# Memory attention's first three batches combined on VectorE, and unread products on TensorE in its first two steps

### What is the reference?

```python
x = x + decoder_layer(layernorm(x), ctx)          # x: 8 batches of 256 rows of 256
# top-2 experts: y = sum over k of expert_weight[k] * expert_output[chosen k]
x = x + experts(layernorm(x))
# memory attention
q = layernorm(x)
qp = q @ Wq.T
idx = argmax(qp @ ctx.T, axis=-1)                 # best context row for every position
mk, mv = split(ctx[idx] @ Wkv.T)
out = softmax(heads(qp) @ mk.T / 4) @ mv          # 16 heads of 16
x = x + out @ Wc.T
# mixture of 16 routed and 2 shared linear experts
u = layernorm(x)
x = x + u + routed(u) + shared(u)
```

### Which lines change?

For batches 0 to 2 ScalarE no longer weighs the gathered expert outputs, and GpSimd no longer adds them. VectorE does both in one fused operation for each of four tiles (`combine`), at step t for batch t+4, just ahead of that batch's statistics. Batch 3 is weighed in parts 6 and 7 of its step; batches 3 to 7 are still added by GpSimd. TensorE gets 64, 9 and 9 products of constant operands in step -3, and 14, 9, 9 and 4 in step -2, into a bank that is not in use yet and whose result nobody reads. The transposition of the keys of batches 0 and 1 moves from part 5 to part 7 of its step.

```diff
--- before.py
+++ after.py
@@ -853,6 +853,7 @@
 
         LEAD, TAIL = 6, 2
         STEPS = range(-LEAD, BATCHES + TAIL)
+        EARLY = 3
 
         def within(n):
             return 0 <= n < BATCHES
@@ -869,7 +870,7 @@
                 for kind, n, at in ((TURN, made, 2), (QUERY, made, 4), (BEST, made, 6)):
                     if p == at and within(n):
                         near[kind, n] = len(near)
-                if p == 5 and within(new) and not within(t):
+                if p == 7 and within(new) and not within(t):
                     far[KEYS, 0, new] = len(far)
                 for kind, k, n, at in ((PV, 3, old, 0), (TOP, 1, t, 1), (OUT, 0, old, 2), (PV, 0, t, 3), (TOP, 0, nxt, 4),
                                        (PV, 1, t, 5), (OUT, 1, old, 6), (PV, 2, t, 7)):
@@ -910,7 +911,7 @@
         Q_ROWS = (HI, LO, HI)
 
         x_loaded, ctx_loaded = ring(sem, "x_loaded", n=BATCHES), ring(sem, "ctx_loaded", n=BATCHES)
-        y_loaded, weighed, added = ring(sem, "y_loaded"), sem("weighed"), sem("added")
+        y_loaded, weighed, added, combined = ring(sem, "y_loaded"), sem("weighed"), sem("added"), sem("combined")
         stats_done, aggregated, var_done, rstd_done, h_normed = (sem(n) for n in (
             "stats_done", "aggregated", "var_done", "rstd_done", "h_normed"))
         near_filled, near_emptied, far_filled, far_emptied = (sem(n) for n in ("near_filled", "near_emptied", "far_filled", "far_emptied"))
@@ -929,7 +930,7 @@
             return far_emptied, far[OUT, 1, n] + 1
 
         def sums_done(n):
-            return added, 2 * n + 2
+            return (combined, 2 * n + 2) if n < EARLY else (added, 2 * (n - EARLY) + 2)
 
         LAST = BATCHES - 1
         flat = "p a b -> p (a b)"
@@ -1109,6 +1110,11 @@
                         mm = nc.tensor.transpose(to[:, gr, :], o_t[n % 2][:, gr, k * P:(k + 1) * P], c.ident[:, :])
                     mm.then_inc(far_filled, 1)
 
+                def run_idle(count):
+                    for _ in range(count):
+                        nc.tensor.matmul(ps_t[1][:, 1, 0:D], wq_hl[:, HI, 0, 0:P], wq_hl[:, HI, 0, :], start=True, stop=True)
+
+                IDLE = {(-3, 2): 64, (-3, 4): 9, (-3, 6): 9, (-2, 2): 14, (-2, 4): 9, (-2, 6): 9, (-2, 7): 4}
                 first, rest = mix_tensor(pe)
                 for t in STEPS:
                     nxt, new, made, old = t + 1, t + 2, t + 3, t - 1
@@ -1127,14 +1133,15 @@
                             values(t, (p - 3) // 2)
                         if p == 4 and within(nxt):
                             turn_maxima(nxt, 0)
-                        if p == 5 and within(new) and not within(t):
-                            turn_keys(new)
+                        run_idle(IDLE.get((t, p), 0))
                         if p == 2 and within(made):
                             turn_rows(made)
                         if p == 4 and within(made):
                             project(made)
                         if p == 6 and within(made):
                             score_rows(made)
+                        if p == 7 and within(new) and not within(t):
+                            turn_keys(new)
                         if t == LAST:
                             first(p)
                 rest()
@@ -1179,7 +1186,10 @@
                         act.wait_ge(t_filled, PAIRS * (n - K_ST + 1))
                     nc.scalar.copy(k_st[n % K_ST][:, :], ps_keys).then_inc(far_emptied, 1)
 
-                WEIGHED = {1: (0, 0), 3: (0, 1), 6: (1, 0), 7: (1, 1)}
+                def weighed_at(p, n):
+                    if n == EARLY:
+                        return {6: ((0, 0), (0, 1)), 7: ((1, 0), (1, 1))}.get(p, ())
+                    return {1: ((0, 0),), 3: ((0, 1),), 6: ((1, 0),), 7: ((1, 1),)}.get(p, ())
 
                 def weigh(n, k, j):
                     if k == 0 and j == 0:
@@ -1201,14 +1211,15 @@
                             copy_outputs(t, (p - 3) // 2)
                         if p == 4 and within(nxt):
                             copy_maxima(nxt, 0)
-                        if p == 5 and within(new) and not within(t):
-                            copy_keys(new)
                         if p == 2 and within(made):
                             rows_high(made)
                         if p == 4 and within(made):
                             queries_high(made)
-                        if p in WEIGHED and within(mixed):
-                            weigh(mixed, *WEIGHED[p])
+                        if p == 7 and within(new) and not within(t):
+                            copy_keys(new)
+                        if EARLY <= mixed < BATCHES:
+                            for k, j in weighed_at(p, mixed):
+                                weigh(mixed, k, j)
                         if t == LAST:
                             first(p)
                 rest()
@@ -1262,8 +1273,20 @@
                     nc.vector.tensor_tensor(att[:, n, k, :, :], ps_outs[:, :, 0:HD],
                                             recip[:, :].unsqueeze(2).to_broadcast([P, HEADS, HD]), ALU.mult).then_inc(far_emptied, 1)
 
+                def combine(n):
+                    dve.wait_ge(x_loaded[n], 16)
+                    dve.wait_ge(y_loaded[n % 2], 16 * 2 * TT * (n // 2 + 1))
+                    for k in range(2):
+                        if k:
+                            dve.wait_ge(combined, 2 * n + 1)
+                        for j in range(TT):
+                            ins = nc.vector.scalar_tensor_tensor(sums[:, n, j, :], y[n % 2][:, k, j, :],
+                                                                 weights[:, k, n * TT + j:n * TT + j + 1], sums[:, n, j, :],
+                                                                 ALU.mult, ALU.add)
+                        ins.then_inc(combined, 1)
+
                 def statistics(n):
-                    dve.wait_ge(added, 2 * n + 2)
+                    dve.wait_ge(*sums_done(n))
                     for k in range(TT):
                         ins = nc.vector.bn_stats(stats[:, k, :], sums[:, n, k, :])
                     ins.then_inc(stats_done, 1)
@@ -1297,6 +1320,8 @@
                             queries_low(made)
                         if p == 7 and within(made):
                             best_row_of(made)
+                        if p == 4 and 0 <= summed < EARLY:
+                            combine(summed)
                         if p == 4 and within(summed):
                             statistics(summed)
                         if p in (2, 6) and within(old):
@@ -1326,7 +1351,7 @@
 
                 def gather_outputs(n):
                     if n >= 2:
-                        pool.wait_ge(added, 2 * (n - 1))
+                        pool.wait_ge(*sums_done(n - 2))
                     for k in range(2):
                         for j in range(TT):
                             at = n * TT + j
@@ -1336,9 +1361,9 @@
                 def add_outputs(n):
                     pool.wait_ge(x_loaded[n], 16)
                     for k in range(2):
-                        pool.wait_ge(weighed, 2 * TT * n + TT * (k + 1))
+                        pool.wait_ge(weighed, 2 * TT * (n - EARLY) + TT * (k + 1))
                         if k:
-                            pool.wait_ge(added, 2 * n + 1)
+                            pool.wait_ge(added, 2 * (n - EARLY) + 1)
                         nc.gpsimd.tensor_tensor(sums[:, n, :, :], sums[:, n, :, :], y[n % 2][:, k, :, :], ALU.add).then_inc(added, 1)
 
                 def root(n):
@@ -1362,7 +1387,7 @@
                         gather_outputs(drawn)
                     if within(summed) and t >= -2:
                         root(summed)
-                    if within(mixed):
+                    if EARLY <= mixed < BATCHES:
                         add_outputs(mixed)
                     if t == LAST:
                         first()
```

### What did one profiled run look like?

How to read it: one execution, slowest core, us unless ns; L and a number is a source line. 1 busy time by engine, 2 the same in 40 slices (tenths; PEclk the granted TensorE clock), 3 DMA queues, 4 the chain that set the end, 5 groups by cost and what they waited for, 6 DMA issues and landing times. The chain is left out here.

```text
span 1258.2 us, 26393 instructions
## 1 busy us (share of the span) xinstructions
PE 1047.9 (83%) x9394; PEld 733.3 (58%) x9394; DVE 885.7 (70%) x2448; ACT 613.2 (49%) x1228; POOL 581.8 (46%) x782
## 2 busy tenths in 40 slices
PE   4987778897389961899999999972688879999998
PEld 2655545454168861688888888861345434555553
DVE  5578878798227747578777887732799766777776
ACT  2276767676345511576667776632387660000000
POOL 4267765343416661577777777747552100000100
PEclk8699999899789975899999999995699799999999
DMA  7443335332001224477777777515332100000000
GB/s 210 135 119 106 100 93 158 96 103 77 13 18 35 76 76 172 184 248 243 250 261 244 254 244 253 193 49 162 101 110 59 42 6 1 18 9 9 10 9 17
DMA packets 111158, 143.56 MB, mean 114 GB/s; under 512 B 12259, under 2 KB 95478, under 8 KB 108086
## 3 DMA queue, kind: packets, MB, share of 16 engines
q1 hardware_dynamic: 106774, 130.86, 32.3%
q0 software_dynamic: 4256, 11.02, 3.0%
HBM read 110.71 MB, written 30.93 MB: 113 GB/s over the span
## 5 line engine op out<-in xcount | busy, mean ns | idle before, releaser
L1922 PE MATMUL moe_ps_u<-moe_x_hl,moe_up_hl 128*128 128x256 f16 x1932 | 219.0, 275 | 4.5 <-DVE moe_x_hl L2013 3.8
L1922 PEld LDWEIGHTS moe_ps_u<-moe_x_hl,moe_up_hl 128*128 128x128 f16 x1932 | 189.1, 99 | 31.0 <-DVE moe_x_hl L2013 4.4
L2201 PE MATMUL mem_ps_t<-wr_hl,mix_u_hl 128*128 128x512 f16 x768 | 173.1, 381 | 0.0
L546 ACT ACTIVATE dec_probs<-dec_ps_t 128x768 f32<-128x768 f32 (+1 forms) x128 | 117.2, 917 | 51.6 <-PE dec_ps_t L445 49.9
L2344 DVE SCALAR_TENSOR_TENSOR mix_acc<-mem_ps_t,mix_shares,mix_acc 128x256 f32<-128x256 f32 x256 | 110.3, 477 | 39.4 <-PE mem_ps_t L2201 39.0
L2201 PEld LDWEIGHTS mem_ps_t<-wr_hl,mix_u_hl 128*128 128x128 f16 x768 | 75.1, 98 | 83.8 <-issue 1.9
L2023 DVE SCALAR_TENSOR_TENSOR moe_mid<-moe_ps_u,moe_mid 128x256 f32<-128x256 f32 x161 | 68.4, 425 | 71.7 <-ACT moe_mid L1974 71.4
L2092 POOL TENSOR_TENSOR moe_mid_hl<-moe_mid,moe_mid_hl 128x256 f16<-128x256 f32 x161 | 109.2, 679 | 12.9
L1934 PE MATMUL moe_ps_y<-moe_down_hl,moe_mid_hl 128*128 128x256 f16 x966 | 109.0, 273 | 0.0
L1974 ACT ACTIVATE moe_mid<-moe_ps_u 128x256 f32<-128x256 f32 x161 | 61.8, 384 | 93.2 <-PE moe_ps_u L1922 92.4
L2090 POOL CAST moe_mid_hl<-moe_mid 128x256 f16<-128x256 f32 x161 | 75.6, 470 | 64.6 <-DVE moe_mid L2023 55.3
(11 more groups left out here) (288 smaller groups left out, 2001.7 us busy)
## 6 DMA issues: line engine op xcount, KB each, us to landing
moe_up_in<-in_moe_w SPq DMA_DIRECT2D x23, 1792.0 KB, 7.5
moe_down_in<-in_moe_w SPq DMA_DIRECT2D x23, 896.0 KB, 4.6
dec_q_dram<-dec_q_hl SPq DMA_DIRECT2D x48, 128.0 KB, 2.2
dec_k_dram<-dec_k_hl SPq DMA_DIRECT2D x48, 128.0 KB, 2.0
dec_q_st<-dec_q_dram SPq DMA_DIRECT2D x64, 96.0 KB, 2.6
dec_k_st<-dec_k_dram SPq DMA_DIRECT2D x64, 96.0 KB, 2.6
ys<-moe_y SPq DMA_DIRECT2D x23, 256.0 KB, 7.8
moe_raw<-in_mix_wr SPq DMA_DIRECT2D x16, 256.0 KB, 7.9
```

The lines of the kernel that those rows point to most:

```text
L546: nc.scalar.activation(probs[p % 4][:, :, 0:w], ps_t[p % 2][:, :, 0:w], ACT.Exp, scale=SCALE).then_inc(exps_done, 1)
L1922: mm = nc.tensor.matmul(bank[:, m, :], up_hl[t.slot][:, w, m, dc, f * P:(f + 1) * P], x_hl[t.slot][:, x, dc, :], start=(dc == 0 and w == x ...
L2201: mm = nc.tensor.matmul(ps_e[fill % RING][:, :, :], u_hl[t.slot][:, r, dc, k * P:(k + 1) * P], wr_hl[:, m, dc, 2 * q:2 * q + 2, :], start= ...
```

### What were the times without the change?

| What | us |
| --- | --- |
| median of three runs | 1263.63 |
| lowest and highest run | 1259.32, 1264.41 |
| span of the profiled execution | 1258.2 |
| VectorE busy in it | 885.7 (70%) |
| TensorE busy in it | 1047.9 (83%) |
| last output of the experts copied by ScalarE, start | 841.65 |
| first gather of memory attention, start | 846.13 |
| first transposition of memory attention, start | 861.59 |
| second batch's weighing, start | 861.80 |
| third batch's normalisation, start | 887.69 |
| first scores of memory attention, start | 888.82 |

### Did it help?

Change in run time: -0.74%.

The kernel takes 1252.16 us with the change (median of 6 runs, 1250.43 to 1254.03) and 1264.02 us without it (median of 6, 1259.32 to 1266.45). The ratio is 0.9926, with a 95% interval from 0.9905 to 0.9946: 9.4 us faster, between 6.8 and 12.0.

The account below looks back on a forecast made before the run. Later steps were taken as a chain bound by VectorE, then by TensorE in the mixture, that only shifts. 7.5 us at the first maxima plus 1.5 us of clock made 9 us: 1263.6 - 9 = 1254.6, predicted 1254.5 us, range 1249.5 to 1260.

Parts of the forecast that it names:

- The sum of batch 0, 3.5 us earlier: Head of memory attention: four fused VectorE operations, about 2 us, replace ScalarE's weighing and GpSimd's add; summed about 3.5 us earlier.
- Batch 0's high part 8 us earlier: Head of memory attention: ScalarE makes the high part right after the transposition, near 860 instead of 867.91; some 8 us gained.
- the larger delay is a queue: In ScalarE's list, weighing waits 4.00 us for batch 2's gather ahead of batch 0's high part; some 8 us gained there.
- First maxima 7.5 us earlier: Batch 0's first score maxima on VectorE expected near 882 instead of 889.96, counted as 7.5 us.
- The products' clock, 1.5 us: Unread products lift TensorE's clock from 0.50, halving real products' time; partly hidden under VectorE and gathers, so 1.5 us.
- All of it carried to the end: Later steps, bound by VectorE, then TensorE in the mixture, only shift; the whole 9 us reaches the kernel's end.
- The way to a slower kernel: Half-clock products ahead of real ones and VectorE's waits delaying low parts cost the gain, some 5 us more: 1269 us; slower 0.04.

### Why was the prediction right in its time, and where it was not?

**The main cause.** Batches 0 to 2 are summed on VectorE as their rows land, so their sums wait neither for ScalarE's list nor for GpSimd's. With the whole change but the unread products, the kernel took 1253.33 us where the kernel before took 1260.96 (ratio 0.9953, 0.9924 to 0.9982), and the first maxima (VectorE's row maxima of batch 0's first attention scores) came 36.5 us after the first gather of memory attention instead of 43.8. The whole change has 36.3. That kernel also has batch 3's later weighing and the keys' later place, which no run separates from the sums.

**The sum of batch 0, 3.5 us earlier: right.** It was done 12.4 us after the first gather before and 9.0 us after. The four fused operations took 1.80 us, where about 2 us was forecast. By its own numbers the forecast's working gives 3.9 us; the rows came later in the kernel after. In the three kernels with unread products the first weighing or fused sum begins 7.1 to 7.2 us after the first gather, in the five without them 6.5 to 6.7; why is not shown.

**Batch 0's high part 8 us earlier: right in size, wrong as the cause.** The high part is the first of two half-precision parts in which a batch's rows go to TensorE, and ScalarE makes it. It starts 8.7 us earlier. But the prediction said that "the larger delay is a queue", ScalarE's, where weighing batch 2 held up batch 0. With the weighing alone moved out of the way, the high part came 5.1 us earlier, the first maxima 0.9 us, and the kernel took 1258.43 us (ratio 0.9989, 0.9964 to 1.0014). This is the step that failed. ScalarE's list was one of two that ended almost together, and the other held the first maxima: GpSimd's list of gathers and adds, with the root of batch 2 at its end (the inverse square root that VectorE's normalisation waits for). The timeline of the kernel before:

```profile
865.72 2.68 POOL L1342 TENSOR_TENSOR mem_sums<-mem_sums,mem_y 128x512 f32<-128x512 f32 x2
...
870.50 0.72 POOL L1350 TENSOR_TENSOR mem_rstd<-mem_var,minus_half 128x2 f32<-128x2 f32 x1
...
876.24 2.67 POOL L1342 TENSOR_TENSOR mem_sums<-mem_sums,mem_y 128x512 f32<-128x512 f32 x2
...
879.40 0.97 POOL L1318 DMA_INDIRECT mem_kv_rows<-table,mem_best_row  x1 [0.49 <-DVE mem_best_row L1254]
...
886.93 0.72 POOL L1350 TENSOR_TENSOR mem_rstd<-mem_var,minus_half 128x2 f32<-128x2 f32 x1
...
887.69 1.68 DVE L1280 TENSOR_SCALAR mem_h_rows<-mem_sums,mem_mv,mem_rstd 128x256 f32<-128x256 f32 x2 [1.59 <-POOL mem_rstd L1350]
```

GpSimd's add of batch 2 ends at 878.91. Its gather of batch 0's keys starts at 879.40, after a wait of 0.49 us for batch 0's best rows, which come by way of ScalarE's high part. So at that gather the two lists end within half a microsecond of one another, and shortening one of them leaves the other.

The gain of 7.6 us at the first maxima adds up along GpSimd's list in the two profiles: the root of batch 1 comes 6.1 us earlier, because its sum no longer stands behind batch 2's gathers, nor its statistics behind batch 0's low part; 2.9 us go between that root and the gather of the keys, where the add of batch 2 and the wait for the best rows stood; 1.1 us come back between the root of batch 2 and the maxima, and 0.3 us at the other gathers. Taking the adds off GpSimd alone didn't do it either: 1264.53 us (ratio 1.0022, 0.9996 to 1.0047), with the first maxima 1.2 us later, since VectorE's list then passed on ScalarE's delay, and GpSimd waited 4.32 us for VectorE. With weighing and adds both moved, and neither fused sums nor products, the first maxima came 5.0 us earlier; the kernel took 1259.31 us where 1261.50 stood (ratio 0.9984, 0.9964 to 1.0004).

The Trainium skill, PSUM — Partial Sum Buffer, section Engine vs sequencer instructions, states: "ScalarE/VectorE/GpSimdE queues are strict FIFO." The trace agrees: in the kernel before, a cast whose input had long been there started at 867.91, only behind a weighing that had waited 4.00 us for its gather.

**First maxima 7.5 us earlier: right.** Measured 7.6 us; "near 882", as the prediction also put it, would be 8.0 us. The prediction did name GpSimd's gathers and root as what still stands ahead of the scores, and that is where VectorE waits after the change, for 5.28 us. With that root alone put ahead of batch 4's gathers in the changed kernel the wait was 0.53 us, the first maxima came at 30.5 us, and the kernel took 1247.47 us.

**The products' clock, 1.5 us: mis-sized.** The term was worked out from the stretch 890:900 of the kernel before, which begins 43.9 us after the first gather, while the last product of the kernel after ends at 29.6 us. The clock did rise with the products: batch 1's projection and scores took 1.48 us each, and 2.71 and 2.74 us in the kernel with the sums and without products. Batch 0's scores, which took 2.74 us before and 1.49 us after, don't show it, since they took 1.48 us without products too. At the first maxima the products were worth 0.2 us, as the time saved ended in VectorE's wait for GpSimd, and the first seven outputs of attention came within 0.1 us of one another with and without them. The products without the sums left the kernel at 1260.24 us, where 1260.96 stood (ratio 1.0006, 0.9987 to 1.0026): by the interval between 1.6 us gained and 3.3 us lost. On top of the sums their worth in the whole time stays open, as the ratios' intervals with them (0.9905 to 0.9946) and without them (0.9924 to 0.9982) overlap.

**All of it carried to the end: the same total by another way.** 9.5 us were gained at the end in the profiles, where 9 was forecast. By the seventh output of attention the gain was 7.0 us; 2.5 us more came between the seventh and the tenth output, where TensorE's granted clock was 0.96 in 960:1000 and had been 0.87 in the kernel before. The products aren't shown to be its cause: a kernel without them had 1.00 in that stretch, and one with them and GpSimd's root first had 0.83. Of the eight profiles taken, five have 27.2 us between those two outputs (granted clock 0.83 to 0.87 in that stretch) and three 23.6 to 24.6 us (0.96 to 1.00); two of these three ran products, and of the five one did. What decides it is open. Each is one execution, so part of the 9.5 us may be of these executions alone. The time's interval, 6.8 to 12.0 us, holds the 7.0 as well as the 9.5. That the sum of the forecast came so close is in part luck: the products' term fell short, and the 2.5 us were not in it.

**The way to a slower kernel** (products in front of real ones at half clock, VectorE's waits for rows holding back the low parts) is there in traces, but small: the second sum waited 0.64 us for its rows, and the nine products ahead of the first projection ran at half clock, 2.13 us, and the projection began 2.83 us after the transposition's start, 2.51 us in a kernel without products.

### What carries over to other kernels?

Where several engines work through lists in order, ask of a late start which list it stands at the end of, and follow that list back; the wait that is largest on one engine can be free, since another list ends later. Moving one of two coupled waits may bring nothing, or pass the delay on, and both together may bring most of the gain, as here at the first maxima; so an edit that brought nothing alone isn't yet ruled out. Work that is made faster, by a higher clock too, should be followed to the next join: if the other side comes later there, nothing is gained until that is moved.

### What did the runs show of the hardware?

VectorE's normalisation slows down beside GpSimd's add. Its two operations took 2.75 us in the kernel after, where they began 0.05 us after GpSimd's two adds (2.66 us), 1.68 us in the kernel before, beside one add of 1.25 us, and 0.80 us with the root put first, ahead of any add. The Trainium skill, SBUF — State Buffer, section Who interferes with whom, states that such a VectorE operation (tensor_scalar, which can enter a two-port mode) and GpSimd contend in that mode for a port pair that one of them holds for its whole instruction. The three durations agree, since VectorE's end comes 0.14 and 0.48 us behind the end of GpSimd's adds; that the operation ran in that mode, no run shows.

Part of the 5.8 us that the root's new place brought at the first maxima is this. The root itself came 4.9 us earlier; the other 0.9 us is what was left of 2.75 less 0.80 us after VectorE's waits for TensorE, 0.25 and 0.65 us.

After 3.76 us without work, the products' clock was gone: granted were 1.00 in 853:857 and 0.50 in 859:865, and the transposition that followed took 1.11 us, as long as in the kernel that ran no products at all. At 1.00, batch 1's took 0.66 us.

The clock rose without unread products too. With the sums and no products, TensorE did batch 0's transposition (1.11 us) and, 1.40 us later, its projection (2.74 us), at 0.50 in 860:864; in 866:872 it had 1.00, and batch 0's scores took 1.48 us. In the kernel before, 6.55 us lay between the same two, the clock stayed at 0.50, and the scores took 2.74 us.
